# Separate instruction orders and PSUM bank tables for history tiles and own tiles

### What does this kernel compute?

```python
def _attn_ref(x, ...):                      # S 2048 tokens, 32 heads of 128
    h = _rmsnorm(x, norm1_w)
    q = _short_conv(h @ wq, conv_q)         # 4 taps, silu
    k = _short_conv(h @ wk, conv_k)
    v = _short_conv(h @ wv, conv_v)
    g = -exp(A_log) * softplus(h @ f_a @ f_b + dt_bias)
    beta = sigmoid(h @ b_w)
    o = _kda(q, k, v, g, beta)              # below
    og = o * sigmoid(h @ g_a @ g_b)
    og = og * rsqrt(mean(og * og) + EPS) * onorm_w
    x = x + og @ wo
    return x + (silu(rmsnorm(x) @ w1) * (rmsnorm(x) @ w3)) @ w2

def _kda step:                              # one token; q and k of unit length
    St = St * exp(gt)
    err = kt @ St
    St = St + bt * outer(kt, vt - err)
    ot = qt @ St
```

### What does the change do?

- The table `BK` becomes two tables: `HIST` for history tiles, in which banks 7 and, for the query projection, 6 are used besides 0 to 5, and `OWN` for own tiles, with banks 0 to 5.
- Products of the tiles at the change from history to own tiles have their banks in a third table, `SWITCH`, by name and tile.
- On TensorE, ScalarE, GpSimd and VectorE `step` becomes `history_step` and `own_step`, each with its own order and its own waits; `own_step` is taken from two steps before the first own tile on.
- Semaphores are added and dropped to fit, some are merged into series, and the order of the weight loads on SyncE is changed. The matmuls and the other operations of a tile, and their shapes, stay as they are.

```diff
-            BK = {"G": (0, 0), "K0": (4, 4), "K1": (5, 5), ...
+            HIST = {"G": 5, "K0": 7, "K1": 5, "K2": 4, "K3": 7, "L0": 7, "L1": 1, "L2": 5, "L3": 4, "L4": 2, "L5": 4, "L6": 4,
+                  "O": 2, "S0": 7, "S1": 7, "S2": 3, "S3": 5, "W0": 7, "W1": 5, "W2": 0, "W3": 4, "Y1": 0,
+                  "Y2": 7, "Y3": 5, "Y4": 2, "Y5": 0, "Y6": 2, "Z1": 0, "Z2": 5, "Z3": 3, "Z4": 5, "Z5": 2,
+                  "Z6": 2, "ZS": 4, "pd": 3, "pk": 3, "pkt": 2, "pq": 6, "pss": 3, "pv": 1, "pvt": 0, "pz": 0}
+            OWN = {"G": 5, "K0": 5, "K1": 0, "K2": 0, "K3": 5, "L0": 0, "L1": 2, "L2": 1, "L3": 3, "L4": 1, "L5": 4, "L6": 0,
...
+            SWITCH = {("K2", -3): 6, ("K2", -2): 0, ("L0", 0): 4, ("L1", -1): 5, ("L1", 0): 0, ("L4", -2): 6, ("L5", -2):
...
             def bk(name, t):
-                return bank[BK[name][t % 2]]
+                return bank[SWITCH.get((name, t - FULL0), (OWN if full(t) else HIST)[name])]
...
                 @block.tensor
...
-                    def step(i):
+                    def history_step(i):
+                        if on(i + 2):
+                            after(eng, "gq1", i + 2)
+                            after(eng, "gk1", i + 2)
+                            level(2, i + 2)
+                        if on(i + 2):
+                            after(eng, "zc1", i + 2)
+                            y_product(1, i + 2)
+                        if on(i + 1):
+                            after(eng, "y6c", i + 1)
+                            after(eng, "rc0", i + 1)
+                            solve(0, i + 1)
...
+                        if on(i + 1):
+                            after(eng, "uc0", i + 1)
+                            state(0, i + 1)
+                        if on(i + 2):
+                            after(eng, "tr1", i + 2)
+                            z_product(2, i + 2)
+                        if on(i + 2):
+                            after(eng, "gq3", i + 2)
+                            after(eng, "gk3", i + 2)
+                            level(4, i + 2)
+                        if full(i): out_sums(i)
+                        if on(i + 2):
+                            after(eng, "st0", i + 1)
+                            after(eng, "zc2", i + 2)
+                            y_product(2, i + 2)
...
+                        if on(i + 2):
+                            after(eng, "tr3", i + 2)
+                            z_product(4, i + 2)
+                        if on(i + 3):
+                            after(eng, "ksq", i + 3)
+                            key_sums(i + 3)
+                        if on(i + 1):
+                            after(eng, "rc2", i + 1)
+                            after(eng, "zp", i + 4)
+                            solve(2, i + 1)
+                        if on(i + 2):
+                            after(eng, "zc4", i + 2)
+                            y_product(4, i + 2)
...
                     for i in range(-4, TILES):
-                        step(i)
+                        (own_step if i >= FULL0 - 2 else history_step)(i)
```

More of the change, by code:

```diff
@@ new lines, in history_step @@
+                        if on(i + 2):
+                            after(eng, "gq4", i + 2)
+                            after(eng, "gk4", i + 2)
+                            level(5, i + 2)
+                        if on(i + 1):
+                            after(eng, "uc1", i + 1)
+                            state(1, i + 1)
+                        if on(i + 2):
+                            after(eng, "zc3", i + 2)
+                            y_product(3, i + 2)
+                        if on(i + 4): project(2, 1, i + 4)
@@ new lines, in history_step @@
+                        if on(i + 1):
+                            after(eng, "rc2", i + 1)
+                            after(eng, "zp", i + 4)
+                            solve(2, i + 1)
+                        if on(i + 2):
+                            after(eng, "zc4", i + 2)
+                            y_product(4, i + 2)
+                        if on(i + 2):
+                            after(eng, "up4", i + 2)
+                            after(eng, "gk5", i + 2)
+                            level(6, i + 2)
@@ new lines, in history_step @@
+                        if on(i): state(3, i)
+                        if on(i + 1):
+                            after(eng, "uc2", i + 1)
+                            state(2, i + 1)
+                        if on(i + 3):
+                            after(eng, "zp", i + 4)
+                            turn_values(i + 3)
+                        if full(i + 1): output(0, i + 1)
+                        if on(i + 2):
+                            after(eng, "st2", i + 1)
+                            after(eng, "tr4", i + 2)
+                            z_product(5, i + 2)
@@ new lines, in history_step @@
+                        if full(i + 2): gate(i + 2)
+                        if on(i + 1):
+                            after(eng, "zc5", i + 2)
+                            errors(3, i + 1)
+                        if full(i + 1): output(1, i + 1)
+                        if on(i + 4):
+                            after(eng, "lev6", i + 2)
+                            after(eng, "kln", i + 3)
+                            project(1, 0, i + 4)
+                        if on(i + 2):
+                            after(eng, "rc3", i + 1)
+                            after(eng, "zc5", i + 2)
+                            after(eng, "gk6", i + 2)
+                            turn_keys(i + 2)
@@ new lines, in history_step @@
+                        if on(i + 1): solve(3, i + 1)
+                        if on(i + 2):
+                            after(eng, "vtc", i + 3)
+                            y_product(5, i + 2)
+                        if full(i): out_product(0, i)
+                        if has_q(i + 4): project(0, 1, i + 4)
+                        if full(i + 1): output(2, i + 1)
+                        if full(i): out_product(1, i)
+                        if full(i + 1): output(3, i + 1)
+                        if on(i + 3):
+                            after(eng, "uc3", i + 1)
+                            after(eng, "qkk", i + 3)
+                            after(eng, "qkq", i + 3)
+                            level(0, i + 3)
@@ new lines, in history_step @@
+                        if on(i + 4): project(1, 1, i + 4)
+                        if on(i + 3):
+                            after(eng, "st3", i)
+                            after(eng, "kodd", i + 3)
+                            after(eng, "gq0", i + 3)
+                            after(eng, "kb0", i + 3)
+                            level(1, i + 3)
+                        if on(i + 2):
+                            after(eng, "y5pc", i + 2)
+                            z_product(6, i + 2)
@@ new lines, in history_step, with own_step @@
+                        if on(i + 2):
+                            after(eng, "zc6", i + 2)
+                            errors(0, i + 2)
+                        if on(i + 3):
+                            after(eng, "lev1", i + 3)
+                            z_product(1, i + 3)
+                        if on(i + 2):
+                            after(eng, "dcp", i + 3)
+                            y_product(6, i + 2)
+                    def own_step(i):
+                        if full(i):
+                            after(eng, "zqa", i)
+                            after(eng, "y6c", i + 1)
+                            out_sums(i)
+                        if on(i + 1):
+                            after(eng, "y6c", i + 1)
+                            after(eng, "qev0", i + 2)
+                            solve(0, i + 1)
+                        if on(i + 2):
+                            after(eng, "tanh", i + 1)
+                            y_product(1, i + 2)
+                        if on(i + 2):
+                            after(eng, "gk1", i + 2)
+                            after(eng, "kt3", i + 3)
+                            level(2, i + 2)
+                        if on(i + 1):
+                            after(eng, "uc0", i + 1)
+                            state(0, i + 1)
+                        if on(i + 4): project(2, 0, i + 4)
+                        if on(i + 1):
+                            after(eng, "st0", i + 1)
+                            errors(1, i + 1)
+                        if on(i + 4): project(2, 1, i + 4)
+                        if on(i + 2):
+                            after(eng, "gk2", i + 2)
+                            after(eng, "gq2", i + 2)
+                            level(3, i + 2)
+                        if on(i + 2):
+                            after(eng, "tr1", i + 2)
+                            z_product(2, i + 2)
+                        if on(i + 1):
+                            after(eng, "rc1", i + 1)
+                            solve(1, i + 1)
+                        if full(i):
```

(284 more changed lines are left out.)

535 lines of the change are left out of this document (279 added, 256 removed), and 14 rows, old and new, of tables (BK, OWN, SWITCH).

### Where does the old version spend its time?

The page is one execution under the profiler, slowest core; times in us unless marked ns, Lnnn a source line. Parts: engine busy times, 40 slices in busy tenths (PEclk is TensorE's granted clock), DMA queues, the critical chain, the costliest instruction groups (busy, mean ns, idle before and its releaser), DMA issues. The chain is left out here.

```text
span 3094.5 us, 169089 instructions; the slowest of 8 cores (3040.8 to 3094.5 us)
## 1 busy us (share of the span) xinstructions
PE 2917.2 (94%) x75668; PEld 2053.0 (66%) x75668; DVE 2451.2 (79%) x6053; ACT 2072.1 (67%) x4855; POOL 1792.6 (58%) x2906
## 2 busy tenths in 40 slices
PE   6899999999999999999999999999999999999988
PEld 4466666666666666666666766766666666666657
DVE  3688888888778777788878777889999999999832
ACT  3577677767766666667766666777777767776632
POOL 1366666666666656566656566666666666666510
PEclk9899999999999989999999989999999999999889
DMA  5001100000000000000000000011110100100000
GB/s 105 18 26 42 34 21 21 22 20 21 19 18 21 19 18 19 21 23 26 26 26 25 26 23 26 28 27 29 29 27 27 28 27 27 29 27 26 10 3 7
DMA packets 144321, 78.60 MB, mean 25 GB/s; under 512 B 27872, under 2 KB 142560, under 8 KB 143600
## 3 DMA queue, kind: packets, MB, share of 16 engines
q1 hardware_dynamic: 143040, 65.64, 7.9%
q0 software_dynamic: 560, 2.16, 0.3%
HBM read 67.24 MB, written 0.52 MB: 22 GB/s over the span
## 5 line engine op out<-in xcount | busy, mean ns | idle before, releaser
L1220 POOL TENSOR_TENSOR KB<-KB,tot 128x256 f32<-128x256 f32 x768 | 535.8, 698 | 974.3 <-PE bank L696 473.7
L643 PE MATMUL bank<-hn,w_qkv 128*128 128x512 f32 (+1 forms) x1280 | 649.2, 589 | 7.3 <-PEq L56 4.2
L1303 DVE SCALAR_TENSOR_TENSOR acc<-bank,HP,acc 128x511 f32<-128x511 f32 (+2 forms) x864 | 635.6, 736 | 3.9 <-ACT hnew L944 3.7
L1354 DVE TENSOR_TENSOR QKF<-QKF,tot 128x256 f32<-128x256 f32 (+1 forms) x768 | 530.8, 691 | 4.1
L696 PEld LDWEIGHTS bank<-QKF,KB 128*32 128x32 f32 x16384 | 181.7, 112 | 269.9 <-DVE QKF L1354 195.9
L937 ACT ACT_TABLE_LOAD x261 | 334.9, 1283 | 7.2 <-PEq L56 3.4
L717 PEld LDWEIGHTS bank<-inv,Am 32*32 32x32 f32 x16384 | 184.0, 108 | 180.2 <-DVE inv L1362 96.3
L1035 ACT ACTIVATE U<-bank,nD 128x128 f32<-128x128 f32 x512 | 187.5, 366 | 172.1 <-PE bank L752 171.6
L1213 POOL TENSOR_TENSOR tot<-tot 128x128 f32<-128x128 f32 (+4 forms) x640 | 281.9, 441 | 10.0
L740 PE MATMUL bank<-invT,Zm 32*32 32x16 f32 x16384 | 240.2, 181 | 36.2 <-issue 35.6
L696 PE MATMUL bank<-QKF,KB 128*32 128x16 f32 (+1 forms) x16384 | 234.8, 189 | 21.5 <-issue 5.2
(11 more groups left out here) (221 smaller groups left out, 6485.4 us busy)
## 6 DMA issues: line engine op xcount, KB each, us to landing
w_qkv<-in_L_attn_wk_dram SPq DMA_DIRECT2D x128, 128.0 KB, 2.2
w_qkv<-in_L_attn_wv_dram SPq DMA_DIRECT2D x128, 128.0 KB, 2.3
w_fb<-in_L_attn_f_b_dram SPq DMA_DIRECT2D x128, 64.0 KB, 1.9
w_qkv<-in_L_attn_wq_dram SPq DMA_DIRECT2D x64, 128.0 KB, 2.3
w_o<-in_L_attn_wo_dram SPq DMA_DIRECT2D x32, 128.0 KB, 2.1
w_s<-in_L_ffn_W_dram SPq DMA_DIRECT2D x3, 1024.0 KB, 11.6
w_s<-in_L_attn_w_dram SPq DMA_DIRECT2D x24, 128.0 KB, 3.3
xs<-in_L_attn_x_dram POOLq DMA_DIRECT2D x1, 2048.0 KB, 17.9
```

The costliest lines, as they stand in the source:

```text
L643: mm = eng.matmul(bk("p" + "qkv"[n_], t)[:, first:], w_qkv[t % 2][:, n_, k, :], hn[:, k, tok], start=(k == 0), stop=(k == KD - 1))
L1220: eng.tensor_tensor(e_, e_, t_.to_broadcast([P, GROUP // (2 * m), m]), ALU.mult).then_inc(ev[f"gk{s}"], 1)
L1303: tell(eng.scalar_tensor_tensor(dst, bk("p" + x_, t)[:, 0:GROUP - sh], w_, dst, ALU.mult, ALU.add), f"{x_}t{j}")
L1354: tell(eng.tensor_tensor(o_, o_, t_.unsqueeze(1).to_broadcast([P, nf, GROUP // (2 * m), m]), ALU.mult), f"gq{s}")
```

### What were the times without the change?

| what | value |
| --- | --- |
| time, median of 3 runs | 3075.32 us |
| profiled execution, its time | 3096.44 us |
| span of its slowest core (core 2) | 3094.5 us |
| spans of the 8 cores | 3040.8 to 3094.5 us |
| mean granted TensorE clock of the cores | 0.959 to 0.972 |
| busy share: PE, weight load, DVE, ACT, POOL | 94%, 66%, 79%, 67%, 58% |
| PE instructions from 1000 to 2000 us (history) | 27,178, clock 0.95 and 0.94 in the halves |
| PE instructions from 2400 to 2700 us (own tiles) | 6,896 |

### What was expected?

The prediction took TensorE to bound the loop in both kinds of tile. It summed 3075 - 20 (idle time over history) - 20 (clock drops) + 5 (own tiles) to about 3040 us, 2990 to 3085 us in 8 of 10 cases.

### Faster or slower?

Slower: a run takes 9.6% more time than it did.

The changed kernel takes 3374.51 us (median of 4 runs, 3355.28 to 3400.04) against 3082.5 us for the kernel before in the same comparison (median of 4 runs, of which 3074.98, 3075.32 and 3089.68 us count and 3144.3 us does not): a ratio of 1.0961, 95% interval 1.0851 to 1.1071. It is slower by about 295 us.

A forecast was written before the change was run, and what follows sets the result against it.

The forecast's parts named there:

- That TensorE bounds the loop: In both kinds of tile: TensorE busy 48.01 of 50 us in a history stretch, 291.62 of 300 us among the own tiles.
- the term for what another order does to TensorE's idle time: History tiles: another order can remove about 10 us of idle time in 1000 us, 20 us over history.
- the wait ahead of Y2: History tiles: only level(4) left between Z2 and Y2, where a state product stood too; 0.3 us more in each of 96.
- The 0.34 us ahead of Y2: History tiles, ahead of y_product(2): idle time said to wait for ScalarE's copy of Z2, the kind another order can remove.
- Fewer banks have to be waited for: New history order: fewer bank waits, named beside key_sums between Z4 and Y4 as support for the 20 us over history.
- Its way to a slower time: History tiles: 0.3 us more wait ahead of Y2, as much again in clock drops, about 3130 us; slower by over 0.5%: 0.15.
- The clock was tied to idle time: History tiles: about 170 us goes with the clock; less idle time spares an eighth of it, another 20 us.
- The own tiles were to win 5 us: Own tiles, 2.8% idle at clock 1.00: their new order wins at most 5 us; the sum has it as + 5.
- gaps within a run of equal matmuls are fixed: History tiles: 0.79 us gap inside 32 equal matmuls, where no wait stands; some 35 of 45 us idle in 1000 us.

### Why was the prediction wrong?

It forecast a gain, 3040 us in a range of 2990 to 3085 us, by new orders that win idle time on TensorE. The kernel took 3374.51 us.

The main cause: in the history steps the change hangs waits of TensorE on events that lie later than what the waiting product needs, three of them right behind the product that starts the round trip. These waits are idle time on the engine that bounds the loop, once a tile, and the granted clock of that engine was lower as well (0.91 against 0.96). With five of them moved or re-aimed and nothing else changed, the kernel went from 3374 to 3194 us; with a sixth the own tiles began at 2098 us as in the kernel before (2097 us) instead of 2315 us. Two such waits alone, put into the kernel before, made it 2.0% slower (1.5 to 2.6%). The 36 us that the own tiles lost are not part of this: TensorE waits more there too, but nothing was tried.

Point by point:

- That TensorE bounds the loop, and that the change removes none of its work, held: the other engines' busy shares fell (VectorE 79 to 70%).
- The step that failed is the term for what another order does to TensorE's idle time, a gain of 20 us over the history tiles. It took the idle time of the trace before as what a new order works on, and priced what a new order may add at one place only, the wait ahead of Y2. A new order can add waits anywhere. Idle time rose from 42 to 101 us in 1000 us, and the history tiles lost 218 us. The full diff had the evidence: `after(eng, "zc5", ...)` and `after(eng, "zc6", ...)` stand directly behind `z_product(5)` and `z_product(6)`, `after(eng, "up4", ...)` directly behind `y_product(4)`. The old order has two state products between Y4 and `level(6)`, and no wait for Z6 at `errors(0)`.
- The gain itself rested on a row read wrongly. The 0.34 us ahead of Y2 was called a wait for ScalarE's copy of Z2; the row puts it down to issue, as the kernel before does with 22.5 of the 22.7 us ahead of its `y_product` matmuls in 1000 us.
- "Fewer banks have to be waited for" was not so: TensorE's waits for other engines rose from 3 to 84 us in 1000 us with a seventh bank in use. It was also not the banks that cost: with six waits re-aimed the same bank tables ran the history part in the old time.
- Its way to a slower time, 0.3 us a tile more ahead of Y2 and 3130 us in all, had the right kind and the wrong place. The row of the `y_product` matmuls lost idle time (22.7 to 12.8 us in 1000 us); the waits came at `errors(0)`, `errors(3)`, `level(6)`, `level(1)` and `level(0)`, products which do not read what they waited for.
- The clock was tied to idle time and taken as a gain of 20 us. Busy time per tile rose by 0.8 us beside 1.4 us of idle time; the clock went from 0.96 to 0.91. The Trainium skill describes this on the page "TensorE: Matmul & The Clock Gate", section "A second HAM failure mode: psum-queue depth-cycling": short, frequent idle moments between groups of matmuls make the clock swing between its two levels. The traces agree in part: no gap of the changed kernel from 1000 to 2000 us is longer than 1.6 us, and with six waits moved the clock is back at 0.95 to 0.98. But with only the waits for the copies of Z5 and Z6 moved it was already back at 0.96, while TensorE was still idle for 89 of 1000 us. So the mean clock does not follow the sum of the idle time, and which gaps bring it down is not shown.
- The own tiles were to win 5 us and lost 36; the sum had even added the 5 us that its sentence called a win.
- That gaps within a run of equal matmuls are fixed, 35 of 45 us, did not hold either. With two waits added to the kernel before, the idle time put down to "issue" fell from between 31 and 36 us in 1000 us, by core, to between 6 and 11 us.

### What carries over to other kernels?

In a hand-ordered pipeline, go through a new order wait by wait on the engine that bounds it: what does this product really read or overwrite, and what does TensorE do between the start of the awaited operation and the wait. A wait on a later event of the same engine is sound and may cost a full round trip per tile (0.47 us behind Z6 here); a semaphore on the operation that is needed left no idle time at the two products that were re-aimed so, `level(6)` and `level(3)`. When one such wait is moved, look at what comes forward: here about half of the idle time of the first two came back at other waits. And the idle time of the old trace bounds only what a reordering can win of it, never its loss.

### What did the runs show of the hardware that was not expected?

The idle time behind a product whose copy by ScalarE is awaited was the same in two orders: 0.47 us behind a 0.68 us product (Z6), 0.38 us behind a 0.44 us one (Z5), in the changed kernel and in the kernel before with these two waits added.

Idle time does not simply add. With these two waits added to the kernel before, 40.6 us of new waits in 1000 us raised TensorE's idle time only from 42 to 58 us (medians of the cores), as the "issue" gaps shrank: from 31 to 36 us by core down to 6 to 11 us. Why they shrank was not tried. Earlier in the loop, from 100 to 1000 us, they shrank less (from 20 to 26 us down to 11 to 18 us), and there the kernel lost more, 24,234 records instead of 25,353.

Nor does the clock follow idle time simply: the changed kernel had 0.91 with 101 us idle in 1000 us, and 0.96 with 89 us idle once it no longer waited right behind Z5 and Z6; the kernel before kept its 0.96 with the same two waits added.
